# Last layer of a four-layer convolution net: order of the norm and count work, operand types of the softmax weights, and widths of the spread products

**Profile.** One profiled execution on the slowest core, in us unless ns is written; L12 is line 12 of the kernel. 1 busy time (PEld: TensorE's weight loads), 2 busy tenths in 40 slices (PEclk: granted clock), 3 DMA queues, 4 the chain that ended last, 5 costly groups with the idle time before them and its releaser, 6 DMA issues.

```text
span 126.0 us, 2713 instructions
## 1 busy us (share of the span) xinstructions
PE 103.3 (82%) x1095; PEld 72.1 (57%) x1095; DVE 86.5 (69%) x235; ACT 41.7 (33%) x95; POOL 37.1 (29%) x44
## 2 busy tenths in 40 slices
PE   6899996607996929999997799962999978997882
PEld 2256642307645627777773399961999722663661
DVE  1745977019699999785934745568555779986772
ACT  4132405300185198857551600034000233250020
POOL 8995712100399300738000100011000005150220
PEclk9999999985599999999999999999999999999999
DMA  2998999990000000000000000000000000000001
GB/s 78 288 390 237 196 201 203 192 201 9 0 0 0 5 3 0 0 3 5 0 0 5 0 0 5 0 5 0 0 3 5 0 0 0 5 0 0 0 0 42
DMA packets 4707, 6.55 MB, mean 52 GB/s; under 512 B 524, under 2 KB 3852, under 8 KB 4696
## 3 DMA queue, kind: packets, MB, share of 16 engines
q1 hardware_dynamic: 4696, 6.40, 21.5%
HBM read 6.27 MB, written 0.13 MB: 51 GB/s over the span
## 4 chain that ended last, share of the span: by engine, by line
PE 44%; DVE 25%; DMA 13%; POOL 7%; issue 4%; ACT 3%; SPq 2%; DVEq 0%; POOLq 0%
PE ps L1023 18%; DMA wband<-in_wb 13%; PE ps L971 11%; DVE st L691 6%; PE ps L982 6%; POOL wband L354 3%; POOL wband L351 3%; DVE ytb L732 3%; PE ps L935 3%; DVE prod L836 2%; DVE maps L754 2%; DVE hats L698 2%; SPq L330 2%; ACT yt L536 1%; DVE t L737 1%
## 5 line engine op out<-in xcount | busy, mean ns | idle before, releaser
L971 PE MATMUL ps<-ident,st 128*128 128x128 f32 x144 | 17.6, 276 | 3.9 <-DVE st L691 3.4
L971 PEld LDWEIGHTS ps<-ident,st 128*128 128x128 f32 x144 | 15.6, 141 | 7.7 <-DVE st L691 4.5
L691 DVE TENSOR_TENSOR st<-hats 128x1024 f32<-128x1024 f32 x14 | 19.9, 1467 | 0.0
L863 PE MATMUL ps<-zeros 128*128 128x512 bf16 x71 | 18.2, 411 | 1.9 <-DVE zeros L596 1.2
L524 ACT ACTIVATE s<-ps 128x512 f32<-128x512 f32 x32 | 16.7, 599 | 6.7 <-PE ps L971 6.7
L1023 PE MATMUL ps<-ytb,wband 128*64 128x96 f32 (+1 forms) x240 | 12.5, 262 | 3.4 <-DVE ytb L732 3.4
L404 POOL TENSOR_TENSOR st<-hats 128x1024 f32<-128x1024 f32 x4 | 11.1, 2773 | 12.3 <-PE ps L971 11.7
L1023 PEld LDWEIGHTS ps<-ytb,wband 128*64 128x64 f32 x240 | 11.6, 136 | 4.3 <-DVE ytb L732 3.8
L863 PEld LDWEIGHTS ps<-zeros 128*128 128x128 bf16 x71 | 6.9, 103 | 10.6 <-issue 2.0
L1023 PE MATMUL ps<-yt,wband 128*64 128x96 f32 (+1 forms) x240 | 12.5, 262 | 0.6 <-DVE yt L717 0.5
L1023 PEld LDWEIGHTS ps<-yt,wband 128*64 128x64 f32 x240 | 11.6, 136 | 1.8 <-issue 1.0
(11 more groups left out here) (165 smaller groups left out, 139.0 us busy)
## 6 DMA issues: line engine op xcount, KB each, us to landing
wband<-in_wb SPq DMA_DIRECT2D x4, 720.0 KB, 11.8
wa<-in_wa SPq DMA_DIRECT2D x1, 576.0 KB, 6.3
taps<-in_taps SPq DMA_DIRECT2D x1, 560.0 KB, 4.9
taps<-in_taps SPq DMA_DIRECT2D x1, 448.0 KB, 3.8
wa<-in_wa SPq DMA_DIRECT2D x1, 324.0 KB, 5.2
wc<-in_wc SPq DMA_DIRECT2D x1, 256.0 KB
sel<-in_sel SPq DMA_DIRECT2D x1, 243.0 KB
cst<-in_cst SPq DMA_DIRECT2D x1, 242.0 KB, 5.2
```

What stands on the lines that cost most here:

```text
L691: v.tensor_tensor(st[:, k % 2, half, :, :].rearrange("p b (y x) -> p b y x", x=W), view(hats[:, half, k, 0, 0:1], (16, B), (1, H), (0, W)) ...
L863: t.matmul(ps[:, bank, :], zeros[:, 0:P], zeros[:, :], start=True, stop=True)
L971: last = t.transpose(ps[:, 1 + e % 6, HW * i + P * half:HW * i + P * half + P], st[:, k % 2, half, 2 * pair + i, P * kb:P * kb + P], ident ...
```

**Old kernel.**

| what | value |
|---|---|
| time, median of 2 runs | 130.04 us (128.38 to 131.70) |
| profiled execution, its own time | 128.08 us |
| profiled span | 126.0 us, 2713 instructions |
| TensorE matmul busy | 103.3 us (82%) |
| VectorE busy | 86.5 us (69%) |
| ScalarE / GpSimd busy | 41.7 us (33%) / 37.1 us (29%) |
| mean granted TensorE clock | 0.973 |
| stretch 104 to 112 us | VectorE 7.71 us busy, GpSimd 3.45, granted clock 1.00 |
| stretch 112 to 117 us | VectorE 3.15 us busy, granted clock 1.00 |
| stretch 117 to 121 us | VectorE 3.65 us busy, TensorE 3.94, granted clock 1.00 |

**Computes.**

```python
# last layer; x is the normed image, float32
avg    = mean of x over channels
df     = abs(laplacian(avg)), then (df - min) / (max - min + 1e-8) per image
kvals  = min(1 + round(7 * df), 9)                    # taps kept per pixel
patches = the 9 shifted copies of x, reflect padding  # (B, C, 9, 256)
cn, pn = x and patches over max(norm over channels, 1e-12)
sim    = einsum('bcp,bckp->bkp', cn, pn)
order  = argsort(-sim)
wts    = exp(sorted sim) * (arange(9) < kvals);  wts = wts / sum(wts)
out    = einsum('bckp,bkp->bcp', sorted patches, wts)
enhanced = out + group_norm(x, 16 groups) * weight + bias
result = enhanced + w2 @ relu(w1 @ enhanced + b1) + b2
```

**Change tried.** The fourth product map and one Laplacian sum move from GpSimd to VectorE. TensorE turns the norms before the group-norm product; the minimum and maximum, the count map and the group-norm scale are placed elsewhere in the order, and the count product comes last in the rank. The rank's weights are 128 columns wide. The softmax weights stay float32: the 36 weights of each line lie twelve to a group of 32 columns, one group for each row of the 3x3 window, and are turned, copied and spread in float32, each group as a product of its own over 32 partitions, with a selector that ScalarE copies from bfloat16. GpSimd zeroes two more buffers early, and three of the four warm-up matmuls ahead of the rank are gone. Three products of 768 columns replace four of 512 and one of 256. Empty lines and the list of semaphores are left out.

```diff
--- before.py
+++ after.py
...
 PARTS3 = 3 * KNN * B
+TRIO = 3 * B
 SPAN = LINE * LINES
...
-CB_EYE, CB_NEG, CB_COUNT, CB_TAP, CB_ONE = 0, LINE, 2 * LINE, 2 * LINE + KNN * B, 2 * LINE + KNN * (B + G)
-NCB = CB_ONE + LINE
+CB_EYE, CB_NEG, CB_COUNT, CB_TAP, CB_ONE = 0, P, 2 * P, 2 * P + KNN * B, 2 * P + KNN * (B + G)
+NCB = CB_ONE + P
...
-WARM = (9, 23, 12, 14, 9, 4)
+WARM = (9, 23, 12, 14, 9, 1)
...
-SPREAD3 = ((3, 0), (7, 8), (4, 2), (5, 4), (6, 6))
+SPREAD_BANKS = (2, 5, 2)
...
         cst = sb("cst", [P, NCST])
-        sel = sb("sel", [PARTS3, KNN * P], BF16)
+        sel16 = sb("sel16", [P, 3 * P], BF16)
+        sel = sb("sel", [P, 3 * P])
         cb = sb("cb", [P, NCB], BF16)
...
         rden = sb("rden", [LINE, G])
-        wf = sb("wf", [LINE, KNN, G])
-        wrest = sb("wrest", [LINE, KNN, G])
-        wparts = sb("wparts", [LINE, LINES, 3, KNN * B], BF16)
-        wrows = sb("wrows", [PARTS3, SPAN], BF16)
+        wf = sb("wf", [LINE, LINES, P])
+        wrows = sb("wrows", [P, SPAN])
         sum3 = sb("sum3", [P, 3, HW])
...
             sp.dma_start(wc[:, :], wc_d).then_inc(wc_loaded, 16)
-            sp.dma_start(sel[:, :], sel_d).then_inc(wc_loaded, 16)
+            sp.wait_ge(sel_zeroed, 1)
+            for r in range(3):
+                sp.dma_start(sel16[Q * r:Q * r + TRIO, :],
+                             sel_d[TRIO * r:TRIO * r + TRIO, 3 * P * r:3 * P * r + 3 * P]).then_inc(wc_loaded, 16)
             sp.dma_start(cb[:, :], cb_d).then_inc(wc_loaded, 16)
...
             g.wait_ge(g_step, own[0])
+            g.memset(sel16[:, :], 0.0).then_inc(sel_zeroed, 1)
+            g.memset(wf[:, :, :], 0.0).then_inc(g_step, 1)
+            own[0] += 1
+            g.wait_ge(g_step, own[0])
             g.memset(dots0[:, :], 0.0).then_inc(borders_zeroed, 1)
...
             g.wait_ge(g3_ready, 1)
-            g.wait_ge(g3p_ready, 3)
-            g.tensor_tensor(maps[:, 4, 0:305], g3p[:, 0:305], g3p[:, 19:324], ALU.mult).then_inc(map_g, 1)
-            g.wait_ge(av_ready, 1)
-            g.tensor_tensor(rows(lap[:, 1, :]), avp[:, 1:1 + H, 0:W], avp[:, 1:1 + H, 2:2 + W],
-                            ALU.add).then_inc(lap_ready, 1)
-            g.wait_ge(gn_ready, 1)
-            g.tensor_scalar(rows(gnout[:, :]), g3v[:, 1:1 + H, 1:1 + W], gn[:, 3:4], par[:, GN_B:GN_B + 1],
-                            ALU.mult, ALU.add).then_inc(gnout_ready, 1)
...
                             ALU.subtract, ALU.min).then_inc(kn_ready, 1)
+            g.wait_ge(gn_ready, 1)
+            g.tensor_scalar(rows(gnout[:, :]), g3v[:, 1:1 + H, 1:1 + W], gn[:, 3:4], par[:, GN_B:GN_B + 1],
+                            ALU.mult, ALU.add).then_inc(gnout_ready, 1)
             g.wait_ge(gnout_ready, 1)
-            g.wait_ge(p3_ready, 2)
+            g.wait_ge(p3_ready, 3)
             g.tensor_tensor(sum3[:, 0, :], prod3[:, 8, :], gnout[:, :], ALU.add).then_inc(s3_ready, 1)
...
                     a.activation(dst, src, ACT.Copy).then_inc(y_laid[pair], 1)
+            a.wait_ge(wc_loaded, 80)
+            a.activation(sel[:, :], sel16[:, :], ACT.Copy).then_inc(sel_ready, 1)
             for pair in range(2):
...
             a.activation(norms0[:, 0:PAD * PAD], ps[0:B, 7, 0:PAD * PAD], ACT.Copy).then_inc(norms0_ready, 1)
-            a.wait_ge(gn_paired, 1)
-            a.activation(gn[:, 1:2], ps[:, 5, 0:1], ACT.Sqrt, bias=par[:, EPS:EPS + 1]).then_inc(gn_std, 1)
             a.wait_ge(norms_turned, 1)
...
             a.activation(dots0[:, 0:PAD * PAD], ps[0:DOTS * B, 1, 0:PAD * PAD], ACT.Copy).then_inc(dots0_ready, 1)
+            a.wait_ge(gn_paired, 1)
+            a.activation(gn[:, 1:2], ps[:, 5, 0:1], ACT.Sqrt, bias=par[:, EPS:EPS + 1]).then_inc(gn_std, 1)
             a.wait_ge(sim_ready, 3)
...
             a.wait_ge(wparts_turned, 1)
-            a.activation(wrows[:, :], ps[0:PARTS3, 0, 0:SPAN], ACT.Copy).then_inc(wrows_ready, 1)
+            a.activation(wrows[:, :], ps[:, 0, 0:SPAN], ACT.Copy).then_inc(wrows_ready, 1)
             for n, pixels in enumerate(HALVES):
...
-            for m, off in ((1, 1), (2, PAD - 1), (3, PAD)):
+            for m, off in ((1, 1), (2, PAD - 1), (3, PAD), (4, PAD + 1)):
                 v.tensor_tensor(maps[:, m, 0:324 - off], g3p[:, 0:324 - off], g3p[:, off:324],
...
             v.wait_ge(av_ready, 1)
+            v.tensor_tensor(rows(lap[:, 1, :]), avp[:, 1:1 + H, 0:W], avp[:, 1:1 + H, 2:2 + W],
+                            ALU.add).then_inc(lap_ready, 1)
             step(v.tensor_tensor(rows(lap[:, 0, :]), avp[:, 0:H, 1:1 + W], avp[:, 2:2 + H, 1:1 + W], ALU.add))
...
                                         op0=ALU.mult, op1=ALU.max))
-            v.tensor_reduce(mm[:, 0:1], df[:, 1, :], AX.X, ALU.max).then_inc(mm_ready, 1)
-            v.tensor_reduce(mm[:, 1:2], df[:, 1, :], AX.X, ALU.min).then_inc(mm_ready, 1)
-            v.wait_ge(gn_std, 1)
-            step(v.reciprocal(gn[:, 2:3], gn[:, 1:2]))
-            v.tensor_tensor(gn[:, 3:4], gn[:, 2:3], par[:, GN_W:GN_W + 1], ALU.mult).then_inc(gn_ready, 1)
-            v.wait_ge(mm_ready, 2)
-            v.tensor_scalar(mm[:, 2:3], mm[:, 0:1], mm[:, 1:2], 1e-8, ALU.subtract, ALU.add).then_inc(mm_ready, 1)
...
             v.tensor_scalar(nc_[:, :, :], nn[:, :, :], 1e-12, None, ALU.max).then_inc(nc_ready, 1)
-            v.wait_ge(mm_ready, 3)
-            v.reciprocal(mm[:, 3:4], mm[:, 2:3]).then_inc(mm_ready, 1)
+            v.tensor_reduce(mm[:, 0:1], df[:, 1, :], AX.X, ALU.max).then_inc(mm_ready, 1)
             v.wait_ge(nc_ready, 1)
...
                             ALU.mult).then_inc(pr_ready, 1)
-            v.wait_ge(mm_ready, 4)
+            v.tensor_reduce(mm[:, 1:2], df[:, 1, :], AX.X, ALU.min).then_inc(mm_ready, 1)
+            v.wait_ge(pr_ready, 1)
+            v.reciprocal(rec[:, :, :], pr[:, :, :]).then_inc(rec_ready, 1)
+            v.wait_ge(mm_ready, 2)
+            step(v.tensor_scalar(mm[:, 2:3], mm[:, 0:1], mm[:, 1:2], 1e-8, ALU.subtract, ALU.add))
+            step(v.reciprocal(mm[:, 3:4], mm[:, 2:3]))
             v.tensor_scalar(df[:, 0, :], df[:, 1, :], mm[:, 1:2], mm[:, 3:4], ALU.subtract,
                             ALU.mult).then_inc(df_ready, 1)
-            v.wait_ge(pr_ready, 1)
-            v.reciprocal(rec[:, :, :], pr[:, :, :]).then_inc(rec_ready, 1)
             v.wait_ge(rec_ready, 1)
...
+            v.wait_ge(gn_std, 1)
+            step(v.reciprocal(gn[:, 2:3], gn[:, 1:2]))
+            v.tensor_tensor(gn[:, 3:4], gn[:, 2:3], par[:, GN_W:GN_W + 1], ALU.mult).then_inc(gn_ready, 1)
...
             step(v.reciprocal(rden[:, :], den[:, :]))
-            every = view(rden[:, 0:1], (0, KNN), (B, LINES), (1, B))
-            def part(n):
-                return view(wparts[:, 0, n, 0:1], (B, KNN), (PARTS3, LINES), (1, B))
-            v.tensor_tensor(wf[:, :, :].rearrange(four, b=B), wts[:, :, :].rearrange(four, b=B), every,
-                            ALU.mult).then_inc(v_step, 1)
-            own[0] += 1
-            step(v.tensor_tensor(part(0), wts[:, :, :].rearrange(four, b=B), every, ALU.mult))
-            step(v.tensor_tensor(wrest[:, :, :].rearrange(four, b=B), wf[:, :, :].rearrange(four, b=B), part(0),
-                                 ALU.subtract))
-            step(v.tensor_copy(part(1), wrest[:, :, :].rearrange(four, b=B)))
-            v.tensor_tensor(part(2), wrest[:, :, :].rearrange(four, b=B), part(1),
-                            ALU.subtract).then_inc(wparts_ready, 1)
-            at = [k // 3 * PAD + k % 3 for k in range(KNN)]
-            for n, (bank, k) in enumerate(SPREAD3):
-                v.wait_ge(wb_done, n + 1)
-                if k == 8:
-                    v.tensor_tensor(rows(prod3[:, 8, :]), rows(ps[:, bank, 0:HW]),
-                                    view(g3p[:, at[8]:at[8] + 1], (PAD, H), (1, W)), ALU.mult).then_inc(p3_ready, 1)
-                else:
-                    v.tensor_tensor(prod3[:, k:k + 2, :].rearrange("p k (h w) -> p k h w", w=W),
-                                    view(ps[:, bank, 0:1], (HW, 2), (W, H), (1, W)),
-                                    view(g3p[:, at[k]:at[k] + 1], (at[k + 1] - at[k], 2), (PAD, H), (1, W)),
-                                    ALU.mult).then_inc(p3_ready, 1)
-            v.wait_ge(p3_ready, 5)
-            step(v.tensor_tensor(sum3[:, 1, :], prod3[:, 6, :], prod3[:, 7, :], ALU.add))
+            for i in range(LINES):
+                v.tensor_tensor(view(wf[:, i, 0:1], (Q, 3), (B, 3), (1, B)),
+                                view(wts[:, 0, B * i:B * i + 1], (3 * G, 3), (G, 3), (1, B)),
+                                view(rden[:, B * i:B * i + 1], (0, 3), (0, 3), (1, B)),
+                                ALU.mult).then_inc(wparts_ready, 1)
+            for c in range(3):
+                v.wait_ge(wb_done, c + 1)
+                v.tensor_tensor(view(prod3[:, c, 0:1], (3 * HW, 3), (W, H), (1, W)),
+                                view(ps[:, SPREAD_BANKS[c], 0:1], (512, 3), (W, H), (1, W)),
```

(65 more changed lines are left out.)

**Estimate beforehand.** The last layer was taken as one chain with nothing beside it: -0.35 (rank) - 0.95 (weights) + 0.1 (transposes) + 1.0 (spread and sum) = -0.2 us, no difference. The forecast was 129.0 us, range 127.4 to 131.2.

**After the run.** The edit cost 3.9% of the run time.

The changed kernel took 133.26 us in the median of 11 runs (131.8 to 136.3), beside 130.4 us for the kernel before (10 runs, 127.27 to 132.28). The ratio is 1.0389, 95% interval 1.0325 to 1.0453: slower. The profiled execution took 133.78 us, with a span of 131.7 us and a mean granted clock of 0.922 (before: 126.0 us and 0.973).

The account below looks back on a forecast made before the run.

Parts of the forecast that it names:

- The lighter warm-up costs nothing.: Ahead of the rank in the last layer: fewer warm-up matmuls were claimed to add no time.
- The base: Whole kernel: profiled execution 128.1 us, median 130.0 us; the time was put at 129.0 us.
- Similarities 0.5 us earlier, counts 0.2 later, rank 0.35 earlier.: Last layer up to the rank: similarities 0.5 us earlier, counts 0.2 later, rank done 0.35 earlier with the count product last.
- the 1.7 estimated: Map products at the start of the last layer: four on VectorE take about 1.7 us, 0.4 each.
- a microsecond: Norms ahead of the rank: TensorE can turn them a microsecond sooner, no longer waiting for the group-norm product.
- Weights 0.95 us shorter.: Softmax weights: five 96x108 operations of 0.27 us become three of 36 elements, about 0.4 in all, 0.95 less.
- its 0.1 for the transposes: Weights' transposes: three in float32 in place of bfloat16 ones give back 0.1 us.
- Spread and sum 1.0 us longer, in row tiles that run side by side.: From row copy's end to sum's end: 5.15 us against 4.15, each spread 0.5 us if its three products are concurrent.
- The prediction's rival, tiles one after another: Spread: 1.5 us each, sum 2.3 us later still, about 131.5 us; over 2% slower given 0.09.
- The arithmetic sum, -0.2 us.: Whole last layer: -0.35 - 0.95 + 0.1 + 1.0 = -0.2 us, taken as no difference.
- The early memsets and the selector's copy are free.: Early in the kernel: memsets fit into idle time of GpSimd, the selector's copy into ScalarE's.

Follow-up runs that it names:

- the float32 part alone: Changed kernel with maps, Laplacian, norm and count order and four warm-ups put back as before; median 132.14 us, ratio 1.0174 to the kernel before.

**Why the prediction was wrong.**

It said 129.0 us, range 127.4 to 131.2, no difference; the changed kernel took 133.26 us, ratio 1.0389 (1.0325 to 1.0453), and in a second comparison 133.63 us, ratio 1.0147 (1.0058 to 1.0236).

**Main cause.** TensorE's clock falls to half in the changed last layer and costs there. In both traces of the changed kernel, TensorE has one warm-up matmul (on zeros, read by nobody) ahead of the rank instead of four, is idle for about 0.7 us, and the granted clock goes from 1.00 to 0.50 in just that time; it stays there for 6.8 us. The nine warm-up matmuls between rank and transposes then take 4.00 us and not 2.10, and the weights, ready 10.27 us after the start of the first map product, wait for TensorE until 12.47. The time at half clock (twice the missing part of the mean granted clock, times the span) was 21.7 us in the mean of six runs of the changed kernel and 16.9 in 17 of the kernel before beside it, and the mean time 132.93 against 130.84 us. Over 53 runs of the kernel before, one us more at half clock went with 0.30 us more of span; by that, an estimate, the 4.8 us more are worth 1.4 of the 2.1 us.

How far the three missing warm-ups are what brings this on is less sure. With the three put back and nothing else, on the same chip, the time at half clock fell from 21.7 to 14.8 us, clear of noise, and the mean time from 132.93 to 131.35 us, a difference of 1.6 us with a 95% interval from -0.1 to 3.2; the ratio to the kernel before was 0.9904 (0.9800 to 1.0008) for 1.0147. But four earlier runs with them put back, on another chip, were 1.5 us over the kernel before in the mean. By the page "TensorE: Matmul & The Clock Gate" of the Trainium skill, section "Terms", time spent at half clock costs half of itself, which for 6.9 us would be about 3.5 us, an estimate. The runs show less, 1.6 us for these 6.9, most likely because much of that time TensorE isn't what the path waits for.

Step by step:

- *"The lighter warm-up costs nothing."* This is the step that failed. The prediction took every stretch of the tail (from the start of the first map product to the last output row) at the clock of the one trace it had, 1.00, and counted warm-up matmuls as filler. Time at half clock in that tail made the changed kernel's weights wait 2.2 us for nine warm-ups in its traces, and with four warm-ups for one the mean was 1.6 us lower. The same edit in the kernel before cost nothing that could be measured (130.69 against 130.66 us), so as far as the runs show it is the lighter warm-up together with the rest of the change that costs.
- *The base.* The forecast of 129.0 us lies between the profiled execution (128.1) and the median of two runs (130.0). The kernel before then took 130.4 us in the median beside the changed one, and 130.7 to 131.0 in the means of its 53 later runs on three chips: of the 4.3 us by which the time missed the forecast, 1.4 lie in the base.
- *Similarities 0.5 us earlier, counts 0.2 later, rank 0.35 earlier.* Right: 0.64 earlier, 0.35 later, and at full clock the masked weights start 0.34 us sooner (8.82 against 9.16 us after the first map). Four maps took 1.66 us for the 1.7 estimated. Only the norms were turned 0.6 us sooner (they started 2.28 us after the first map for 2.87), not a microsecond.
- *Weights 0.95 us shorter.* Right: 1.33 us against 2.28. But they bring little while nine warm-ups stand ahead of the transposes: even at full clock the transposes start 0.36 us after the weights are ready (0.14 in the kernel before), at half clock 2.2. The prediction left the nine out altogether; its 0.1 for the transposes should have been 0.3 (0.81 us from weights to row copy, against 0.50).
- *Spread and sum 1.0 us longer, in row tiles that run side by side.* Right in mechanism, 0.2 short in size: from the end of the row copy to the end of the sum 5.36 us against 4.15. The twelve passes of the first two spreads took 1.16 us, where twelve full passes of the sum take 2.86, 2.5 times as long. The page "TensorE: Matmul & The Clock Gate" of the Trainium skill, section "Measured speedup vs the span model", has 3.07 times for four such tiles of 512 columns; 2.5 times for three of 256 is in line with it. The prediction's rival, tiles one after another, didn't happen.
- *The arithmetic sum, -0.2 us.* With the measured sizes it is -0.34 - 0.95 + 0.3 + 1.2 = +0.2 us at full clock. That there is no gain in the change, even with the clock kept, is the part of the forecast that held.
- *The early memsets and the selector's copy are free.* Right as far as shown: alone they gave 130.73 us in four runs against 130.66.

**The profile before was a lucky one.** Its mean granted clock was 0.973; in 53 later runs of the same kernel none was above 0.947, and their time at half clock was about 17 us, against 6.8 in that profile (2 x 0.027 x 126). Of the 5.7 us between the two profiled spans, 3.26 lie ahead of the changed layer. There the changed kernel itself started its first map product at 107.71 us in one execution and 105.63 in another, and with three in place of the nine warm-ups at 103.44. So this part is not the change's. The other 2.46 us, from the first map product to the last output row, are about 0.2 of arithmetic and 2.2 of clock.

**What stays open.** The half clock also meets the tail of the kernel before in some executions: tails of 20.95 us with one warm-up for four and of 21.27 with only the early memsets and copy added, for 19.45. In both the clock fell 6.0 and 5.7 us after the first map, before TensorE came to the warm-ups ahead of the rank, so their number can't be the reason there. With the float32 part alone, which has all four, it fell at 7.0 us, while they ran. In the changed kernel with all four it fell later, in the sum, in both traces. So the idle 0.7 us ahead of the rank isn't needed for the clock to fall, and four warm-ups don't keep it up for certain; why it falls where it does is not shown. The whole costs 2.1 us in the mean on one chip, where its halves, put alone into the kernel, cost 0.1 (the order of the work ahead of the rank, with one warm-up) and 0.8 (float32 weights, spread and products, with four) on another; with a standard error of some 0.5 us on each, whether the whole is more than its halves isn't settled. Nor is why the first comparison gave 3.4 us and 1.0389, and the later one 2.1 us and 1.0147.

**What to carry to other kernels.**

Before removing filler matmuls because an edit made them look superfluous, work out how long TensorE will then stand idle, and count the filler that remains ahead of real work at up to twice its time: nine that took 2.10 us took 4.00 at half clock, and stood on the path. Read more than one execution's granted clock before taking it as the kernel's; with run times that spread over 5 us, one trace is one draw. A saving on another engine is worth nothing up to the end of whatever stands ahead of its consumer in the consumer's own order.

**What the runs showed of the hardware.**

- Half-clock stretches come and go between executions of one program: the mean granted clock of the kernel before ran from 0.909 to 0.973, its span from 125.8 to 131.6 us.
- In the traces of the changed kernel, half-clock stretches moved with the warm-ups and didn't go away: with four ahead of the rank the stretch began 13.8 us after the first map and not at 6.9, with the nine taken away it lasted to 17.1 us and not 13.8. The page "TensorE: Matmul & The Clock Gate" of the Trainium skill, section "What's actually happening", says that the throttled clock is the default and activity releases it. The traces agree in part: both drops in the changed kernel began while TensorE was idle for some 0.7 us, but with three for the nine warm-ups the clock fell at 109.4 us, in the middle of 1.03 us of matmuls.
- Time at half clock went with less than half of itself in this kernel: 0.30 us of span per us over 53 runs of the kernel before.
- VectorE's second and third map products took 1.10 and 0.88 us beside GpSimd's product and sum, and 0.47 each with GpSimd idle; the first took 0.50 both times.
- Float32 products over 32 partitions in three row groups of the array ran side by side: 0.097 us per pass of 256 columns (1.16 / 12) against 0.24 for full passes.
